# Expert results stored to their token's row as each slot finishes, and slot weights streamed from DRAM

## The diff under test

- xs_sorted gets rows of 129 values: the last is the token's number, written into a column beside the normalized tokens; padding rows carry a number past all tokens.
- fc is no longer loaded whole at the start and copied per slot by VectorE; SyncE loads 256 KB of it per slot into one of four buffers.
- Per slot ScalarE takes tanh(y/2) and VectorE forms (1 + tanh) * y; the factor of one half stays in s, where L1260 puts it. The gate per chunk and its tanh are gone.
- Per slot GpSimd takes the minimum of the token numbers and a spare row, and stores the 128 rows by an indirect store to the tokens' rows of g_rows in DRAM; plain loads bring g_rows in after the last slot.

```diff
@@ -120,8 +123,8 @@
 def build(nc, x, consts, wq, wk, w_vr, fc, projT, w_value, w_point, w_outT, w_proj, loraA_T, wiT,
           loraB_T, woT, col_w, row_w, out):
-    xs_dram = nc.dram_tensor("xs_sorted", [SLOTS * P, D], F32).ap()
-    ys_dram = nc.dram_tensor("ys_sorted", [SLOTS * P, D], F32).ap()
+    xs_dram = nc.dram_tensor("xs_sorted", [SLOTS * P, ROW], F32).ap()
+    g_dram = nc.dram_tensor("g_rows", [(TILES + 4) * P, D], F32).ap()
     ctx = ExitStack()
     with ctx:
         def sb(name, shape, dt=F32):
...
@@ -371,35 +376,48 @@
             sp.dma_start(xs_dram.rearrange("(s p) d -> p s d", p=P), over(zeros[:, :], SLOTS)).then_inc(pad_zeroed, 16)
+            def load_fc(t, u):
+
+                at = sp.value_load(expert_col[0:1, bass.ds(t, 1)], min_val=0, max_val=(E0 - 1) * HD)
+                sp.dma_start(fc_stage[u], fc[:, bass.ds(at, HD)]).then_inc(fc_loaded[u], 16)
+
+            sp.wait_ge(experts_known, 1)
+            for t in range(4):
+                load_fc(t, t)
             sp.wait_ge(xs_scattered, 16 * TILES)
             def load_xs(t, u):
                 sp.dma_start(xs[u][:, :], xs_rows[bass.ds(t, 1)].rearrange("s p d -> p (s d)")).then_inc(xs_loaded[u], 16)
-
-            def store_ys(t, u):
-                sp.wait_ge(y_kept, 1 + t + 1)
-                sp.dma_start(ys_rows[bass.ds(t, 1)].rearrange("s p d -> p (s d)"), ys[u][:, :]).then_inc(ys_stored[u], 16)
             for t in range(4):
                 load_xs(t, t)
             for t in range(4):
                 sp.wait_ge(xs_turned, t + 1)
+                sp.wait_ge(row_tokens_kept, t + 1)
                 load_xs(t + 4, t)
-            store_ys(0, 0)
+                sp.wait_ge(h_done, t + 1)
+                load_fc(t + 4, t)
             with sp.Fori(1, SLOTS // 4 - 1) as i:
                 for u in range(4):
                     sp.wait_ge(xs_turned, 4 * i + u + 1)
+                    sp.wait_ge(row_tokens_kept, 4 * i + u + 1)
                     load_xs(4 * i + u + 4, u)
-                    store_ys(4 * i + u - 3, (u + 1) % 4)
+                    sp.wait_ge(h_done, 4 * i + u + 1)
+                    load_fc(4 * i + u + 4, u)
             for t in range(SLOTS // 4 * 4, SLOTS):
                 sp.wait_ge(xs_turned, t - 3)
+                sp.wait_ge(row_tokens_kept, t - 3)
                 load_xs(t, t % 4)
-                store_ys(t - 7, (t - 7) % 4)
-            for t in range(SLOTS - 7, SLOTS):
-                store_ys(t, t % 4)
-
+                sp.wait_ge(h_done, t - 3)
+                load_fc(t, t % 4)
+
+            for u in range(4):
+                sp.wait_ge(ys_stored[u], 16 * ((SLOTS - u + 3) // 4))
             for c in range(GROUPS):
-                sp.wait_ge(g_gathered[c], 16 * GROUP)
+                sp.dma_start(g_tok[:, GROUP * c:GROUP * c + GROUP, :],
+                             g_dram[GROUP * c * P:GROUP * (c + 1) * P, :].rearrange("(i p) d -> p i d", p=P)).then_inc(g_gathered[c], 16)
+            for c in range(GROUPS):
+                sp.wait_ge(g_gathered[c], 16)
                 sp.sem_inc(g_ready, 1)
             with sp.Fori(0, BATCH) as b:
                 for k in range(2):
...
@@ -423,6 +442,7 @@
             pool.wait_ge(consts_loaded, 16)
+            pool.tensor_copy(xn_tok[:, :, D:ROW].rearrange("p t d -> p (t d)"), const("token")).then_inc(tokens_written, 1)
             with pool.Fori(0, GROUPS // 2) as i:
                 steps.loop(i, 2)
                 for u in range(2):
...
@@ -438,21 +458,43 @@
             pool.wait_ge(slots_known, 1)
             pool.wait_ge(pad_zeroed, 16)
+            pool.wait_ge(tokens_written, 1)
             pool.wait_ge(xn_kept, 2 + GROUPS)
             for i in range(TILES):
                 pool.indirect_dma_start(out=xs_dram, out_offset=bass.IndirectOffsetOnAxis(ap=slot[:, i:i + 1], axis=0),
                                         in_=xn_tok[:, i, :], in_offset=None).then_inc(xs_scattered, 16)
-            def gather(c):
-                for i in range(GROUP * c, GROUP * c + GROUP):
-                    pool.indirect_dma_start(out=g_tok[:, i, :], out_offset=None, in_=ys_dram,
-                                            in_offset=bass.IndirectOffsetOnAxis(ap=slot[:, i:i + 1], axis=0)
-                                            ).then_inc(g_gathered[c], 16)
-
-            for u in range(4):
-                pool.wait_ge(ys_stored[u], 16 + 16 * ((SLOTS - u + 3) // 4))
-
+            def row_tokens(t, i, u):
+
+                pool.wait_ge(xs_loaded[u], 16 * (i + 1))
+                if not isinstance(i, int) or i:
+                    pool.wait_ge(ys_stored[u], 16 * i)
+                alone(pool, waits_passed)
+                pool.tensor_scalar(row_token[u][:, :], xs[u][:, D:ROW], const("spare_row")[:, u:u + 1], None, ALU.min).then_inc(row_tokens_kept, 1)
+
+            def scatter_ys(t, u):
+
+                pool.wait_ge(row_tokens_kept, t + 1)
+                pool.wait_ge(y_kept, 2 + t + 1)
+                alone(pool, waits_passed)
+                pool.indirect_dma_start(out=g_dram, out_offset=bass.IndirectOffsetOnAxis(ap=row_token[u][:, :], axis=0),
+                                        in_=ys[u][:, :], in_offset=None).then_inc(ys_stored[u], 16)
+
+            def turn(i):
+                for u in range(4):
+                    row_tokens(4 * i + u + 2, i + (u + 2) // 4, (u + 2) % 4)
+                    scatter_ys(4 * i + u, u)
+
+            for t in range(2):
+                row_tokens(t, 0, t)
+            turn(0)
+            with pool.Fori(1, EXPERT_TURNS) as i:
+                turn(i)
+            for t in range(4 * EXPERT_TURNS, SLOTS):
+                if t + 2 < SLOTS:
+                    row_tokens(t + 2, (t + 2) // 4, (t + 2) % 4)
+                scatter_ys(t, t % 4)
             def gated(c):
...
@@ -509,19 +554,12 @@
                     finish(b - 1, k)
                 if not first:
                     product(c - 1)
-                for later in gathers:
-                    gather(later)
-
-            gather(0)
-            gated(0)
-            gather(1)
-            mix_x(0)
+
+            mixed(0)
             deviation(GROUPS)
-            gated(1)
-            gather(2)
-            gather(3)
-            chunk(0, 0, first=True, gathers=(4, 5))
-            chunk(0, 1, gathers=(6, 7))
+            mixed(1)
+            chunk(0, 0, first=True)
+            chunk(0, 1)
             with pool.Fori(1, BATCH - 1) as b:
                 steps.loop(b - 1, 6)
                 for k in range(2):
...
@@ -638,28 +675,21 @@
                 act.wait_ge(h_ready, t + 1)
                 act.activation(hT[u % 2][:, :], h_relu[u % 2][:, :], ACT.Square).then_inc(hT_ready, 1)
-            def y_out(t, i, u):
+            def y_tanhs(t, u):
+
                 act.wait_ge(y_done, t + 1)
-                act.wait_ge(ys_stored[u], 16 + 16 * i)
-                act.activation(ys[u][:, :], tile_of(bank[6 + u % 2], 0), ACT.Copy).then_inc(y_kept, 1)
+                act.wait_ge(y_kept, 1 + t)
+                act.activation(y_tanh[u % 2], tile_of(bank[6 + u % 2], 0), ACT.Tanh, scale=0.5).then_inc(y_tanh_ready, 1)
             square(0, 0)
             with act.Fori(0, EXPERT_TURNS) as i:
                 for u in range(4):
                     square(4 * i + u + 1, (u + 1) % 4)
-                    y_out(4 * i + u, i, u)
+                    y_tanhs(4 * i + u, u)
             for t in range(4 * EXPERT_TURNS, SLOTS):
                 if t + 1 < SLOTS:
                     square(t + 1, (t + 1) % 4)
-                y_out(t, t // 4, t % 4)
-
-            def gate_tanhs(c):
-
-                act.wait_ge(g_ready, c + 1)
-                if not isinstance(c, int) or c:
-                    act.wait_ge(gs_gated, c)
-                alone(act, waits_passed)
-                act.activation(gate_tanh, g_tok[:, bass.ts(c, GROUP), :], ACT.Tanh, scale=0.5).then_inc(gate_tanh_ready, 1)
+                y_tanhs(t, t % 4)
             def mixed_norm(c):
...
@@ -1295,44 +1322,40 @@
                     dve.wait_ge(hT_ready, 1 + t - 1)
                 dve.tensor_scalar(h_relu[u % 2][:, :], bank[2 + u % 2], 0.0, None, ALU.max).then_inc(h_ready, 1)
-            def stage(t, u):
-
-                at = dve.value_load(expert_col[0:1, bass.ds(t, 1)], min_val=0, max_val=(E0 - 1) * HD)
-                if not isinstance(t, int) or t >= 2:
-                    dve.wait_ge(h_done, t - 1)
-                dve.tensor_copy(fc_stage[u % 2], fc_sb[:, bass.ds(at, HD)]).then_inc(fc_ready, 1)
-
-            dve.wait_ge(moe_w_loaded, 32)
-            dve.wait_ge(experts_known, 1)
+            def silu(t, i, u):
+
+                dve.wait_ge(y_tanh_ready, t + 1)
+                if not isinstance(i, int) or i:
+                    dve.wait_ge(ys_stored[u], 16 * i)
+                dve.scalar_tensor_tensor(ys[u][:, :], y_tanh[u % 2], 1.0, tile_of(bank[6 + u % 2], 0), ALU.add, ALU.mult).then_inc(y_kept, 1)
+
             dve.wait_ge(masked_max, BT * ATT1 + 2)
```

(98 more changed lines are left out.)

2 lines of the change are left out of this document (1 added, 1 removed).

## The computation

```python
xn = _layernorm(x, axis=-1)
s = _L0_attn_ref(xn, WQ, WK, WV)
# _L0_ffn_ref:
logits = jnp.einsum('btd,ed->bte', x, router_w)
expert_ids = jnp.argmax(jax.nn.softmax(logits, axis=-1), axis=-1)
mask = jax.nn.one_hot(expert_ids, E, dtype=x.dtype)
h = jnp.square(jax.nn.relu(jnp.einsum('btd,edh->ebth', x, expert_fc)))
out_e = jnp.einsum('ebth,edh->ebtd', h, expert_proj)
output = jnp.einsum('ebtd,bte->btd', out_e, mask)
# back in the block:
g = _silu(output)
x = x + s * g
```

## The kernel as it stood

| What | Before |
|---|---|
| median of three runs | 449.5 us |
| profiled execution, its own time | 450.36 us |
| its span in the profile | 448.6 us |
| mean granted TensorE clock | 0.957 of full speed |
| busy: TensorE, VectorE, ScalarE, GpSimd | 376.3, 335.3, 272.8, 204.2 us |
| x_tok<-in_x, 4 loads of 512 KB, issue to landing | 14.3 us (median) |
| fc_sb<-in_fc, 2048 KB, issue to landing | 11.6 us |
| scatter into xs_sorted on GpSimd, first start to last landing | 78.6 to 124.8 us |
| expert stage, first up to last down (L939, L947) | 128 to 207 us |
| L421 on GpSimd, 128x4 with a scalar, mean | 0.28 us |
| gap after each indirect transfer in a row on GpSimd | 0.30 us |
| VectorE busy in 128 to 208 us | 54.0 us of 80 |
| GpSimd busy in 128 to 208 us | 0 us |
| VectorE busy in 300 to 350 and in 350 to 400 us (chunks) | 45.9 and 46.2 us of 50 |
| last L1083 matmuls of chunks 1 to 7 start at | 290.9, 318.1, 343.7, 369.1, 394.7, 417.9, 438.9 us |

### Its profile

One profiled execution on the slowest core, in us unless ns is written; L12 is line 12 of the kernel. 1 busy time (PEld: TensorE's weight loads), 2 busy tenths in 40 slices (PEclk: granted clock), 3 DMA queues, 4 the chain that ended last, 5 costly groups with the idle time before them and its releaser, 6 DMA issues.

```text
span 448.6 us, 8464 instructions
## 1 busy us (share of the span) xinstructions
PE 376.3 (84%) x2201; PEld 283.7 (63%) x2202; DVE 335.3 (75%) x913; ACT 272.8 (61%) x610; POOL 204.2 (46%) x166
## 2 busy tenths in 40 slices
PE   0467989999989999999857969988797979889974
PEld 0455767777679999997643445655646456565634
DVE  2465788877757666666836588979899998999973
ACT  1547657666634444345535858796695958688852
POOL 1332000777700000002765785889385683919471
PEclk9969999999989999999979896999899998999998
DMA  8981000111112222211101010010000000000001
GB/s 239 414 248 53 1 1 1 41 48 47 47 53 68 68 64 70 64 53 32 35 23 30 1 48 0 13 35 14 12 0 25 1 23 0 23 0 1 26 23 47
DMA packets 28857, 22.34 MB, mean 50 GB/s; under 512 B 2849, under 2 KB 27042, under 8 KB 28578
## 3 DMA queue, kind: packets, MB, share of 16 engines
q1 hardware_dynamic: 24768, 12.33, 9.5%
q10 hardware_dynamic: 2018, 5.55, 3.3%
q0 software_dynamic: 2048, 4.20, 3.2%
HBM read 12.76 MB, written 9.31 MB: 49 GB/s over the span
## 4 chain that ended last, share of the span: by engine, by line
PE 33%; DVE 26%; POOL 13%; issue 11%; ACT 11%; DMA 6%; DVEq 1%; SPq 1%; ACTq 0%; POOLq 0%
PE psum L939 8%; PE psum L947 8%; POOL xs_sorted L443 8%; DMA x_tok<-in_x 5%; ACT xn_tok L690 3%; PE psum L880 2%; PE psum L1083 2%; DVE score L1448 2%; DVE score L1247 2%; ACT xn_tok L699 2%; PE psum L856 2%; DVE shift L1347 2%; DVE xn_tok L1436 2%; POOL fc_sb L449 2%; DVE xnT L1440 2%
## 5 line engine op out<-in xcount | busy, mean ns | idle before, releaser
L449 POOL DMA_INDIRECT fc_sb<-ys_sorted,slot x32 | 33.3, 1042 | 95.5 <-DMA ys_sorted<-ys 86.6
L443 POOL DMA_INDIRECT xs_sorted<-xn_tok,slot x32 | 35.4, 1107 | 50.4 <-DVE slot L1234 40.9
L939 PE MATMUL psum<-xsT,hidden 128*128 128x128 f32 x312 | 43.1, 283 | 0.2 <-DVE xsT L1290 0.2
L880 PE MATMUL psum<-v_tok,probT 128*128 (+1 forms) x288 | 40.2, 287 | 3.3 <-ACT probT L607 3.1
L947 PE MATMUL psum<-projT_sb,hT 128*128 x312 | 42.2, 278 | 0.8 <-ACT ys L644 0.8
L602 ACT ACTIVATE score<-score,nmax 128x1024 f32<-128x1024 f32 (+7 forms) x32 | 24.8, 774 | 29.3 <-DVE nmax L1248 29.1
L880 PEld LDWEIGHTS psum<-v_tok,probT 128*128 128x128 f32 x288 | 36.4, 200 | 5.9 <-issue 4.2
L939 PEld LDWEIGHTS psum<-xsT,hidden 128*128 128x128 f32 x312 | 39.1, 197 | 1.5 <-issue 1.3
L947 PEld LDWEIGHTS psum<-projT_sb,hT 128*128 128x128 f32 x312 | 37.9, 192 | 1.5 <-issue 1.4
L644 ACT ACTIVATE ys<-psum 128x128 f32<-128x128 f32 x39 | 10.8, 278 | 43.9 <-PE psum L947 43.9
L856 PE MATMUL psum<-xnT,qT 128*128 (+4 forms) x96 | 36.5, 489 | 0.4 <-ACT qT L569 0.4
(11 more groups left out here) (184 smaller groups left out, 952.3 us busy)
## 6 DMA issues: line engine op xcount, KB each, us to landing
xs_sorted<-zeros SPq DMA_DIRECT2D x1, 2496.0 KB, 11.2
xs<-xs_sorted SPq DMA_DIRECT2D x39, 64.0 KB, 1.8
ys_sorted<-ys SPq DMA_DIRECT2D x39, 64.0 KB, 1.5
x_tok<-in_x SPq DMA_DIRECT2D x4, 512.0 KB, 14.3
fc_sb<-in_fc ACTq DMA_DIRECT2D x1, 2048.0 KB, 11.6
projT_sb<-in_projT ACTq DMA_DIRECT2D x1, 2048.0 KB, 16.4
out<-probT SPq DMA_DIRECT2D x4, 256.0 KB, 2.3
out<-score SPq DMA_DIRECT2D x4, 256.0 KB, 2.3
```

Of the source, the lines that this page charges most:

```text
L443: pool.indirect_dma_start(out=xs_dram, out_offset=bass.IndirectOffsetOnAxis(ap=slot[:, i:i + 1], axis=0), in_=xn_tok[:, i, :], in_offset=N ...
L449: pool.indirect_dma_start(out=g_tok[:, i, :], out_offset=None, in_=ys_dram, in_offset=bass.IndirectOffsetOnAxis(ap=slot[:, i:i + 1], axis= ...
L880: ins = pe.matmul(tile_of(bank[7], 0), tile_of(probT[p % 2], k), token_tile(v_tok, BT * b + k), start=(k == 0), stop=(k == j))
L939: ins = pe.matmul(tile_of(bank[2 + u % 2], k), tile_of(fc_stage[u % 2], k), xsT[u % 2][:, :], start=True, stop=True)
```

## Timing with the edit

The edit saved 2.4% of the run time.

The changed kernel took 437.85 us (median of four runs, 437.68 to 441.37) against 449.49 us before, a ratio of 0.976 with a 95% interval of 0.972 to 0.980. The profiled execution took 437.68 us, with a span of 435.8 us. The kernel before was timed again beside the experiments, with medians of 449.9 us (E1, E2, E4, E5) and 450.3 us (E6, E7); each experiment's ratio is against the one beside it, with its 95% interval.

What follows compares the result with a forecast made beforehand. TensorE set the expert stage's pace at 1.90 us per slot; GpSimd's work and the store loop were to make it 2.1. Terms −4 + 8 − 3 − 2 − 7 = −8 took 449.5 to 441 us, range 430 to 457.

Steps and rivals of the forecast that it cites:

- the expert stage: 39 slots: GpSimd's new work and a loop through store landings raise 1.90 us per slot to 2.1, +8 us.
- The start: VectorE waits 6.45 us for a batch of x beside the fc load; without it 3 to 5 us sooner, −4 us.
- row numbers that wait for the landing of a store: Expert stage: minimum of slot t+2 waits until store t−2 lands; this loop needs at least 1.85 us per slot.
- The gathers: 32 gathers on GpSimd, 33.3 us, give way to eight plain loads: −3 us in chunks, −2 us in last attention.
- The gate: Gate and tanh leave six chunks where VectorE is over nine tenths busy; 1.38 us on the chain, −7 us.
- VectorE's copies of the weights: Expert stage: the copies go, but were held to be beside the chain, so no gain was counted.
- The forecast's way to a slower kernel: Expert stage: later store landings plus GpSimd loop overhead give 2.5 us per slot, +23 us, about 456 us; slower had chance 0.25.

Runs made afterwards that it cites:

- E1: The kernel before, with the 2 MB load of fc issued behind the loads of x, on SyncE's queue: 445.34 us, ratio 0.991.
- E2: The kernel before, with silu per slot alone and no gate in the chunks; weight copies, plain stores and gathers stay: 450.16 us, ratio 1.002.
- E4: The kernel before plus silu per slot and streamed weights, with plain stores by SyncE and gathers kept: 450.91 us, ratio 1.003.
- E5: The changed kernel with eight buffers of row numbers in place of four, without the wait for an earlier store's landing: 436.89 us, ratio 0.972.
- E6: Silu per slot, streamed weights and gathers as in E4, but GpSimd and not SyncE issues the plain stores: 437.99 us, ratio 0.973.
- E7: The changed kernel with the silu alone undone, tanh and gate back in the chunks: 444.24 us, ratio 0.988.

## Review

### Why the prediction was right, and which term was mis-sized

The forecast was 441 us, faster, and the kernel took 437.85 us: −11.6 us where −8 were forecast. The direction was right; most of the difference is one term, the expert stage, forecast at +8 us and measured at +3.6.

The main cause, outright: two parts carry the gain of 11.6 us. Taking the 2 MB load of fc away from beside the loads of x is worth 4.6 us (in the kernel before with that load issued behind x, and nothing else changed, 445.3 us against 449.9). Moving the silu from the chunks to the slots is worth 6.4 us (the changed kernel with the gate back in the chunks took 444.2 us against 437.85), mainly because TensorE waits for VectorE in the chunks: for one of its results 9.7 us in four waits with the gate there and 4.7 without, between 300 and 400 us. The exchange of gathers for indirect stores per slot is worth nothing measurable by itself: with plain stores issued by GpSimd and the gathers kept, the kernel took 438.0 us. The streamed weights and this exchange together bring little more by themselves: with all of the change but the silu the kernel took 444.2 us, where the fc load moved alone gave 445.3.

The start (forecast −4 us, because the fc load delays a batch of x). Right: VectorE's wait fell from 6.45 to 1.48 us, and the first up product came 5.3 us sooner.

The expert stage (forecast 2.1 us per slot instead of 1.90, +8 us). This is the term that was mis-sized: it measured +3.6 us. The pace of the changed kernel was forecast well, since 78.3 us over the 38 steps from the first to the last slot's up products is about 2.06 us. But the 1.90 us per slot were read from an undisturbed stretch, and over the same 38 steps the kernel before had 74.7 us, 1.97 us each. The mechanism, row numbers that wait for the landing of a store, is real: with eight lists of row numbers in place of four, and so without that wait, the stage took 75.5 us. A hint was in the table of the kernel before: 79 us from first up to last down is 2.03 us for each of 39 slots, though this also holds the last slot's own way from up to down.

The gathers (forecast −3 us in two chunks, −2 us in the last attention). In the chunks right, and near in size: against the kernel with plain stores by GpSimd and the gathers kept they are 3.9 us shorter, and this lies in one chunk and not in two (a step of 22.9 us in place of 27.3). For the last attention the size is not shown. It is 2.1 us shorter than before (65.1 against 67.2 us) and 2.9 shorter than with the gathers kept, but with eight lists of row numbers, also without gathers, it took 67.2 us. The indirect stores give back 5.6 us of all this in the expert stage (78.3 us, against 72.7 with plain stores by GpSimd).

The gate (forecast −7 us from six chunks with busy VectorE). Right in mechanism and near in size: putting it back cost 5.6 us in the chunks, in four of their seven steps, and 1.2 in the last attention, less 1.3 in the expert stage.

What the forecast did not see is that the parts lean on each other. It held VectorE's copies of the weights to be beside the chain and gave their going no gain. But silu per slot alone, in the kernel before, brought nothing (450.2 us against 449.9): it saved 6.0 us in the chunks, and the expert stage, in which VectorE still copied weights for each slot, grew by 3.2 us. With the weights streamed it costs 1.3 us there; that the copies make this difference is argued from the two numbers. Streaming in turn needs room on SyncE: silu, streamed weights and the stores left on SyncE took 450.9 us, with an expert stage of 85.5 us, since three issues and a register read take 2.3 us per slot. Moving just the stores to GpSimd, idle in that stage, gave 438.0 us. So the stores had to leave SyncE; that they are indirect was not needed.

The forecast's way to a slower kernel, 2.5 us per slot, did not happen: a store's landing took 2.62 us on the chain and not a microsecond more than the 2.23 us of before, and GpSimd's stores took 1.04 us each (median). What stays open is why removing the store's wait gained 2.8 us in the expert stage but at most 1.0 us in the whole (436.9 against 437.85 us, within their spread). The lead of 2.3 us at the last up product had shrunk to 0.2 us at the first sampling product, at the same mean granted clock, 0.68, from 224 to 240 us.

### What to carry to other kernels

When a change is added to a stage, price its turns by the time from the first to the last start of one product over the steps between, not by one undisturbed turn. Before streaming per turn on one queue, add up that queue's own issues and register reads: a queue can be the pace while its DMA engines have room, and an engine that idles in that stage is the place for one of the issues. When a change has several parts, undo each from the new kernel as well as adding it to the old: silu per slot was worth 0 us in the old kernel and 6.4 us in the new one.

### What the runs showed of the hardware

- A store's indirect form cost GpSimd 1.04 us (median) for 128 rows, a plain store of the same 64 KB issued by GpSimd 0.54 us, and by SyncE 0.35 us of its queue.
- On SyncE's queue, in the rounds shown of the kernel that issues all three transfers there, the step from one issue to a load whose address comes from a register read was 1.16 to 1.18 us, against 0.54 to 0.63 us for the other steps of the round.
- Rows of 516 bytes in the sorted buffer, where they had 512, left the scatter as it was: 1107 ns in the mean both before and after, and 2.33 us to the last landing against 2.23.
- Loading 256 KB of weights per slot, at a DMA share of 0.69 from 140 to 180 us, did not hold TensorE back: with plain stores by GpSimd the stage was the shortest of all, 72.7 us.
